# A gated two-layer attention kernel: values from transposed keys in the first attention; one product for keys and values, and a layer norm on ScalarE, in the second

**Profiler page.** The page is one execution under the profiler, slowest core; times in us unless marked ns, Lnnn a source line. Parts: engine busy times, 40 slices in busy tenths (PEclk is TensorE's granted clock), DMA queues, the critical chain, the costliest instruction groups (busy, mean ns, idle before and its releaser), DMA issues.

```text
span 796.8 us, 13109 instructions
## 1 busy us (share of the span) xinstructions
PE 666.5 (84%) x3588; PEld 546.7 (69%) x3589; DVE 599.3 (75%) x1435; ACT 388.6 (49%) x750; POOL 472.1 (59%) x428
## 2 busy tenths in 40 slices
PE   6898397988777887777886799999835999999994
PEld 5785174676555676555675678888625899999993
DVE  3786999999999999999999358899854455545540
ACT  3442575765666765666766445555510333223321
POOL 2114678766787666787677416777621555566551
PEclk9999789988889988889989799999955999999998
DMA  6522000000000000000000065656020111111120
GB/s 235 198 76 67 0 1 0 1 1 1 0 0 0 0 0 0 0 0 0 0 1 0 1 232 185 197 171 225 22 69 13 38 52 54 55 52 47 46 48 8
DMA packets 19729, 41.73 MB, mean 52 GB/s; under 512 B 4014, under 2 KB 12207, under 8 KB 19057
## 3 DMA queue, kind: packets, MB, share of 16 engines
q1 hardware_dynamic: 14400, 26.24, 10.2%
q0 software_dynamic: 3312, 8.13, 3.7%
q10 hardware_dynamic: 1984, 6.98, 2.5%
HBM read 37.14 MB, written 5.11 MB: 53 GB/s over the span
## 4 chain that ended last, share of the span: by engine, by line
PE 49%; DVE 28%; issue 13%; DMA 5%; POOL 2%; ACT 1%; DVEq 1%; SPq 0%; POOLq 0%; ACTq 0%
PE bank L1294 8%; DVE region L592 7%; DVE region L584 7%; PE bank L1160 6%; PE bank L1104 5%; PE table_dots L1280 4%; DMA region<-tokens,index_in 4%; DVE xn L347 3%; PE bank L1280 3%; PE bank L1153 3%; PE bank L1212 2%; PE bank L1043 2%; PE bank L1214 2%; DVE region L586 2%; PE bank L1194 2%
## 5 line engine op out<-in xcount | busy, mean ns | idle before, releaser
L431 POOL TENSOR_TENSOR region<-region 128x1024 f32<-128x1024 f32 x64 | 153.9, 2434 | 10.0 <-ACT region L928 10.0
L592 DVE TENSOR_TENSOR region<-region 128x1088 f32<-128x1088 f32 x64 | 156.8, 2452 | 0.0
L352 POOL TENSOR_TENSOR rstd<-ve,neg_half 128x1 f32<-128x1 f32 x71 | 39.3, 554 | 166.8 <-DVE ve L343 166.8
L901 ACT ACTIVATE region<-region,rz 128x1088 f32<-128x1088 f32 x64 | 75.2, 1201 | 64.4 <-DVE region L592 64.4
L440 POOL TENSOR_TENSOR region<-region 128x1088 f32<-128x1088 f32 x32 | 81.4, 2546 | 30.9 <-ACT region L901 30.9
L1294 PE MATMUL bank<-region 128*128 x368 | 83.4, 380 | 0.8 <-DVE region L822 0.8
L1104 PE MATMUL bank<-region 128*128 128x256 f32 x256 | 82.0, 479 | 0.8 <-DVE xs L600 0.8
L584 DVE SCALAR_TENSOR_TENSOR region<-region,table_dots 128x1024 f32<-128x1024 f32 x64 | 81.3, 1271 | 1.0 <-issue 0.8
L1153 PE MATMUL bank<-ident,region 128*128 128x128 f32 x128 | 28.2, 393 | 56.6 <-DVE region L630 56.6
L1294 PEld LDWEIGHTS bank<-region 128*128 128x128 f32 x368 | 68.1, 190 | 9.5 <-issue 1.2
L1104 PEld LDWEIGHTS bank<-region 128*128 128x128 f32 x256 | 61.9, 250 | 18.0 <-issue 6.7
(11 more groups left out here) (197 smaller groups left out, 1476.0 us busy)
## 6 DMA issues: line engine op xcount, KB each, us to landing
region<-in_w SPq DMA_DIRECT2D x32, 512.0 KB, 4.8
ctxb<-in_ctxT SPq DMA_DIRECT2D x32, 128.0 KB, 2.1
xs<-in_x SPq DMA_DIRECT2D x16, 128.0 KB, 2.3
tokens<-xs SPq DMA_DIRECT2D x16, 128.0 KB, 4.4
region<-in_demb ACTq DMA_DIRECT2D x1, 1024.0 KB, 4.9
region<-in_wup ACTq DMA_DIRECT2D x1, 1024.0 KB, 4.7
region<-in_wdn ACTq DMA_DIRECT2D x1, 1024.0 KB, 5.5
region<-in_uemb ACTq DMA_DIRECT2D x1, 1024.0 KB, 4.8
```

Of the source, the lines that this page charges most:

```text
L431: pool.tensor_tensor(grid[:, r, h, 0:HID].rearrange("p (a b) -> p a b", b=NK), simS[:, r, h * NK:h * NK + NX].unsqueeze(2).to_broadcast([P ...
L592: dve.tensor_tensor(picked[:, r, h], picked[:, r, h], grid[:, r, h], ALU.mult).then_inc(b["zz"], 1)
L901: act.activation(picked[:, q, h], picked[:, q, h], ACT.Silu, scale=rz[:, q, h:h + 1])\
```

**Timings so far.**

| quantity | value |
|---|---|
| time, median of 3 runs | 799.61 us (798.88 to 800.79) |
| span of the profiled execution | 796.8 us |
| PE / DVE / ACT / POOL busy, whole span | 666.5 / 599.3 / 388.6 / 472.1 us |
| first attention, full steps, 30 to 60 us | PE 29.82, DVE 26.75, ACT 14.43 of 30 us |
| one step there (TensorE's values product, start 39.72 to start 42.88) | 3.16 us |
| in that step, ScalarE: exponential, then biased keys | 0.37 us at 40.17, 0.62 us at 40.53 |
| second attention, full steps, 490 to 550 us | PE 59.54, DVE 55.43, ACT 33.78, POOL 44.12 of 60 us |
| one step there (start 496.26 to start 503.33 of the keys product) | 7.07 us |
| granted TensorE clock in both stretches | 1.00 |

**Computes.**

```python
# x: (16, 128, 256) float32, ctx: (16, 128, 256)
# first attention, on _layernorm(x)
trans_q = einsum('bqh,oh->bqo', proj_q, W) + b            # proj_q is ctx: "biased keys" below
att_norm = softmax(einsum('bph,bqh->bpq', proj_p, trans_q))
att_vec = einsum('bpq,bqh->bph', att_norm, proj_q)
out = relu(einsum('bph,oh->bpo', att_vec, W) + b)
x = x + tanh(g_xattn[0]) * out
...
# second attention, on audio = _layernorm(x), video = ctx
Q = elu(audio @ Wq.T + bq) + 1
K = elu(video @ Wk.T + bk) + 1
V = video @ Wv.T + bv
KV = einsum('btd,bte->bde', K, V)
attn = einsum('btd,bde->bte', Q, KV) / (Q * K.sum(axis=1)[:, None, :] + 1e-6)
out = _layernorm(audio + attn @ Wo.T + bo, gamma, beta)
x = x + tanh(g_xattn[1]) * out
```

**Modification.** In the first attention the values are no longer a product of context and W: TensorE transposes the keys that ScalarE has already biased (`tqs`) into tokens by features. As the softmax weights add up to one once divided by their sum, the bias is then in the result, so VectorE applies relu and 1/sum in one pass and the gate and the residual in a second; a third pass is dropped. The copy of the transposed x from the accumulation bank moves from VectorE to ScalarE, ahead of the biasing of the keys. In the second attention keys and values come from one product of 512 columns into one bank; the key bias, which was a product of a row of ones with the bias, is added by VectorE together with the value bias over 512 columns, and ScalarE reads the keys from there. The first layer norm of that block is applied by ScalarE as scale and shift, after it has copied `kvs`, with the shift computed on GpSimd.

```diff
@@ -156,6 +156,7 @@
         mv = sb("mv", [P, 2, 2])
         ve = sb("ve", [P, 2])
         rstd = sb("rstd", [P, 2])
+        shift = sb("shift", [P, 2])
         xn = sb("xn", [P, 2, D])
         xT = sb("xT", [P, 2, KC, P])
 
@@ -194,7 +194,7 @@
 
         at3 = 0
         audio, at3 = carve(region3, at3, T, D)
-        v_c, at3 = carve(region3, at3, 2, D + 1)
+        kv_c, at3 = carve(region3, at3, 2, 2 * D + 1)
         k1, at3 = carve(region3, at3, 2, D)
         kvs, at3 = carve(region3, at3, 2, KC, D + 1)
         q1T, at3 = carve(region3, at3, 2, KC, P)
@@ -288,6 +288,7 @@
         r_b0, r_bk, r_bv, r_bo, r_gamma, r_beta = (row(D) for _ in range(6))
         r_bgate, r_gates = row(E), row(4)
         assert col == NR
+        r_bkv = rowb[:, D:3 * D]
 
         waits_taken = sem("waits_taken")
 
@@ -369,7 +370,7 @@
             def load_a(t, q, live):
                 wait(sp, ln_bn, t - 1)
                 sp.dma_start(x_at(t), x[tile_of(t)].rearrange("a p d -> (a p) d")).then_inc(ld_x[q], 16)
-                wait(sp, a["vw"], t - 1)
+                wait(sp, a["tq"], t - 1)
                 sp.dma_start(ctxb[:, q], ctxT[tile_of(t)].rearrange("a p k n -> (a p) k n")).then_inc(ld_ca[q], 16)
                 if isinstance(t, int) and t == 0:
                     sp.dma_start(w0s, w0).then_inc(ld_w0, 16)
@@ -382,7 +383,7 @@
             def load_c(t, q, live):
                 if 0 in live:
                     if isinstance(t, int):
-                        sp.wait_ge(a["vw"], T)
+                        sp.wait_ge(a["tq"], T)
                     wait(sp, c["kv"], t - 1)
                     sp.dma_start(ctxb[:, q], ctxT[tile_of(t)].rearrange("a p k n -> (a p) k n")).then_inc(ld_cc[q], 16)
                 if 1 in live:
@@ -466,7 +467,9 @@
 
             def step_c(t, q, live):
                 if 0 in live:
-                    ln_rstd(pool, q, t, c["ve"], c["rstd"])
+                    pool.wait_ge(c["ve"], t + 1)
+                    scale_and_shift(rstd[:, q:q + 1], shift[:, q:q + 1], ve[:, q:q + 1], mv[:, q, 0:1],
+                                    c["rstd"], c["shift"], t)
                 if 6 in live:
                     pool.wait_ge(d["ve"], t - 5)
                     scale_and_shift(rstd3[:, q:q + 1], shift3[:, q:q + 1], ve3[:, q:q + 1], mv3[:, q, 0:1],
@@ -555,24 +558,19 @@
                     s = t - 4
                     dve.wait_ge(a["o"], s + 1)
                     held(dve, a["ri"], s + 1)
-                    dve.scalar_tensor_tensor(out=u_buf[:, q], in0=outA[q][:, 0:D], scalar=rsum[:, q:q + 1],
-                                             in1=r_b0, op0=ALU.mult, op1=ALU.add).then_inc(a["u"], 1)
+                    dve.tensor_scalar(u_buf[:, q], outA[q][:, 0:D], 0.0, rsum[:, q:q + 1], ALU.max, ALU.mult)\
+                       .then_inc(a["u"], 1)
                 if 0 in live:
+                    wait(dve, a["xT"], t - 1)
                     ln_apply(dve, xn[:, q], x_at(t), q, t, a["rstd"], a["xn"])
-                if 4 in live:
-                    dve.wait_ge(a["u"], s + 1)
-                    dve.tensor_scalar(r_buf[:, q], u_buf[:, q], 0.0, gate[:, 0:1], ALU.max, ALU.mult)\
-                       .then_inc(a["r"], 1)
                 if 2 in live:
                     dve.wait_ge(a["sc"], t - 1)
                     dve.tensor_reduce(nmax[:, q:q + 1], scoresA[q][:, 0:P], AX.X, ALU.max, negate=True)\
                         .then_inc(a["mx"], 1)
                 if 4 in live:
-                    dve.wait_ge(a["r"], s + 1)
-                    dve.tensor_tensor(x_at(s), x_at(s), r_buf[:, q], ALU.add).then_inc(a["x"], 1)
-                if 1 in live:
-                    dve.wait_ge(a["xT"], t)
-                    dve.tensor_copy(xT[:, 1 - q].rearrange("p k n -> p (k n)"), banks[0][:, 0:D]).then_inc(a["xTs"], 1)
+                    dve.wait_ge(a["u"], s + 1)
+                    dve.scalar_tensor_tensor(out=x_at(s), in0=u_buf[:, q], scalar=gate[:, 0:1], in1=x_at(s),
+                                             op0=ALU.mult, op1=ALU.add).then_inc(a["x"], 1)
 
             def pick(s, r, h):
 
@@ -683,9 +681,10 @@
                     dve.wait_ge(c["x"], t - 5)
                     dve.bn_stats(stats3[:, q, :], x_at(t - 6)).then_inc(ln3_bn, 1)
                 if isinstance(t, int) and t == 0:
-                    dve.memset(v_c[:, :, D:D + 1], 1.0).then_inc(c["ones"], 1)
+                    dve.memset(kv_c[:, :, 2 * D:2 * D + 1], 1.0).then_inc(c["ones"], 1)
                 if 0 in live:
                     dve.wait_ge(b["x"], t + 1)
+                    wait(dve, c["shift"], 2 * (t - 1))
                     ln_stats(dve, x_at(t), q, t + 2 * T, c["ve"])
                 if 6 in live:
                     held(dve, ln3_bn, t - 5)
@@ -702,12 +701,6 @@
                     wait(dve, c["x"], s - 1)
                     dve.tensor_tensor(res[:, q], banks[7][:, 0:D], audio[:, tile_of(s)].rearrange("p a d -> p (a d)"),
                                       ALU.add).then_inc(c["r"], 1)
-                if 0 in live:
-                    if isinstance(t, int) and t < 2:
-                        dve.wait_ge(b["xT"], T)
-                    wait(dve, c["xT"], t - 1)
-                    wait(dve, c["ab"], t - 1)
-                    ln_apply(dve, xn[:, q], x_at(t), q, t, c["rstd"], c["xn"])
                 if 4 in live:
                     dve.wait_ge(c["r"], s + 1)
                     dve.bn_stats(stats2[:, q, :], res[:, q]).then_inc(ln2_bn, 1)
@@ -715,7 +708,8 @@
                     s, r = t - 1, 1 - q
                     dve.wait_ge(c["kv"], s + 1)
                     wait(dve, c["kvm"], s - 1)
-                    dve.tensor_tensor(v_c[:, r, 0:D], banks[5][:, 0:D], r_bv, ALU.add).then_inc(c["vb"], 1)
+                    wait(dve, c["kex"], s - 1)
+                    dve.tensor_tensor(kv_c[:, r, 0:2 * D], banks[1][:, 0:2 * D], r_bkv, ALU.add).then_inc(c["vb"], 1)
                 if 4 in live:
                     s = t - 4
                     held(dve, ln2_bn, s + 1)
@@ -888,6 +882,10 @@
                                    accum_out=esum[:, q:q + 1]).then_inc(a["ex"], 1)
                 if 1 in live:
                     s, r = t - 1, 1 - q
+                    act.wait_ge(a["xT"], s + 1)
+                    wait(act, a["sc"], s - 1)
+                    act.activation(xT[:, r].rearrange("p k n -> p (k n)"), banks[0][:, 0:D], ACT.Copy)\
+                       .then_inc(a["xTs"], 1)
                     act.wait_ge(a["tq"], s + 1)
                     wait(act, a["sc"], s - 1)
                     for k in range(KC):
@@ -987,10 +985,10 @@
                     s, r = t - 1, 1 - q
                     if isinstance(t, int) and t <= 2:
                         act.wait_ge(b["sum1"], 2 * T)
-                    act.wait_ge(c["kv"], s + 1)
+                    act.wait_ge(c["vb"], s + 1)
                     wait(act, c["kvm"], s - 1)
-                    act.activation(kexp[:, r], banks[1][:, 0:D], ACT.Exp)
-                    act.activation(k1[:, r], banks[1][:, 0:D], ACT.Relu).then_inc(c["kex"], 1)
+                    act.activation(kexp[:, r], kv_c[:, r, 0:D], ACT.Exp)
+                    act.activation(k1[:, r], kv_c[:, r, 0:D], ACT.Relu).then_inc(c["kex"], 1)
                 if 2 in live:
                     s = t - 2
                     act.wait_ge(c["kvm"], s + 1)
@@ -999,6 +997,14 @@
                     for k in range(KC):
                         last = act.activation(kvs[:, q, k], banks[2 + k][:, 0:D + 1], ACT.Copy)
                     last.then_inc(c["kvms"], 1)
+                if 0 in live:
+                    if isinstance(t, int) and t < 2:
+                        act.wait_ge(b["xT"], T)
+                    held(act, c["shift"], 2 * t + 2)
+                    wait(act, c["xT"], t - 1)
+                    wait(act, c["ab"], t - 1)
+                    act.activation(xn[:, q], x_at(t), ACT.Identity, bias=shift[:, q:q + 1],
+                                   scale=rstd[:, q:q + 1]).then_inc(c["xn"], 1)
                 if 6 in live:
                     s = t - 6
                     held(act, d["shift"], 2 * s + 2)
@@ -1056,9 +1062,8 @@
                 if 2 in live:
                     s = t - 2
                     wait(pe, a["vws"], s)
-                    for k in range(KC):
-                        last = pe.matmul(banks[2][:, 0:D], ctxb[:, q, k], w0s[:, k], start=(k == 0), stop=(k == KC - 1))
-                    last.then_inc(a["vw"], 1)
+                    pe.wait_ge(a["tqs"], s + 1)
+                    transpose2(banks[2], tqs[:, q].rearrange("p k n -> p (k n)"), a["vw"])
                 if 4 in live:
                     s = t - 4
                     pe.wait_ge(a["pts"], s + 1)
@@ -1205,13 +1210,9 @@
                 if 1 in live:
                     s, r = t - 1, 1 - q
                     pe.wait_ge(ld_cc[r], loads(s, r))
-                    wait(pe, c["kex"], s)
                     wait(pe, c["vb"], s)
```

(14 more changed lines are left out.)

**Effect.** The kernel now needs 3.3% more time.

The changed kernel takes 825.61 us (median of 4 runs, 824.37 to 826.01), the kernel before took 800.2 us beside it: a ratio of 1.0328, 95% interval 1.0298 to 1.0358. It is slower by 25.4 us.

The account below looks back on a forecast made before the run. The prediction took TensorE to set the pace in both attentions, with ScalarE already at the limit in the second. It summed 799.6 + 1.5 (first attention) + 3.5 (second) = 804.6, about 804 us, range 796 to 810 us.

Parts of the forecast that it names:

- +3.5 us: Second attention: total predicted loss, +0.3 us a tile over 9 full steps and +0.15 us over 5 earlier ones.
- First attention, +1.5 us: First attention: transposes wait for ScalarE's biased keys, step about 3.3 us, +0.1 us on some 13 tiles.
- TensorE's 0.82 us less a tile in the second attention: Second attention: three TensorE pieces become one product of 1.72 us, saving 0.82 us a tile.
- The way over VectorE and ScalarE: Second attention: biasing (0.8 us with hand-overs) and layer norm (0.5 to 0.6) add 1.3 us before TensorE's next step.
- +0.3 us a tile over 9 full steps: Second attention: 1.3 us of new wait less 0.82 us saved, less about 0.15 us of slack, per full step.
- nothing beyond: Second attention: VectorE, busy 6.5 of 7.07 us, loses 0.15 to 0.3 us and has no further effect.
- 0.15 us for each of five earlier ones: Second attention: smaller loss of +0.15 us a step over 5 steps before the full ones.
- The other side: Both attentions: hand-overs hide behind TensorE, savings of 0.65 and 0.82 us on 14 tiles each, near 779 us; faster: 0.21.

**Why the prediction was right in its direction and wrong in its size.**

The prediction was slower, 804 us, 796 to 810; measured were 825.61 us. The main cause lies in the second attention: TensorE begins a step only on ScalarE's last instruction, a layer norm, and ScalarE's two layer norms stand behind the keys, which now wait for VectorE's bias pass. Moving these two instructions ahead of the keys on ScalarE, with all work unchanged, showed it: the kernel fell from 825.6 to 805.3 us. The prediction had read this path from the trace. What failed is the size of that term, +3.5 us predicted against 24.5 us measured with the second attention changed alone.

- **First attention, +1.5 us: the number came out near, by luck.** TensorE's step was to grow from 3.2 to 3.3 us, as the transposes wait for ScalarE's keys. The wait is there, but the steps grew from 3.20 to 3.52 us on the mean, and a wait of 3.4 us early on was followed by the lower clock (0.50 granted). With this part alone changed, TensorE came to the last tile's keys product 6.0 us late. The prediction's sum gave 3.23 us a step, and +0.1 us on 13 tiles is 1.3; it took 1.65 us from the transposes to the row maximum, where the trace has 1.8 to 1.9, as VectorE applies a layer norm (0.40 us) between the scores and the row maximum. Most of the 6.0 us disappeared in the overlap with the dense block, which the prediction did not consider, and the kernel took 801.44 us against 799.45: +2.0 us.
- **TensorE's 0.82 us less a tile in the second attention.** Right as work (the product of 512 columns takes 1.72 us in the chain of waits), and worth nothing.
- **The way over VectorE and ScalarE.** These prices were right: the bias pass took 0.67 to 0.69 us (predicted 0.67), the norm 0.59 us (predicted 0.5 to 0.6), and from the bias pass to TensorE's next step it was 3.0 us. The Trainium skill, "VectorE: DVE Perf Modes", section "The TRN2 errata", gives a float32 sum of two tensors (N + 151)/0.96 ns, 691 ns for 512 elements; this trace agrees, with 0.67 to 0.69 us, one operand being in an accumulation bank. The Trainium skill, "ScalarE: Activation LUTs", section "What ACT_TABLE_LOAD costs", gives an activation 186 ns + 0.833 ns an element, and about 93 ns for each scale or bias read from a tile, from which an estimate for the norm is 585 ns; the trace agrees, with 0.59 us.
- **"+0.3 us a tile over 9 full steps": this step failed.** It closed the loop over one step of TensorE and took VectorE as giving "nothing beyond". Over one step that sum comes to about 7.2 us with the measured pieces at full clock: 4.13 from the step's start to the end of the keys and values product, 0.04 to the bias pass, 3.03 to the next step. But VectorE waits for TensorE's product with Q, needs 6.71 us from there to the next bias pass, and that pass now releases TensorE: the loop closes over two steps, 5.9 + 0.1 + 6.7 + 3.0 = 15.7 us, 7.85 us each. With TensorE's waits filled by products whose result isn't read, two steps took 15.71 us, and 15.27 and 15.87 in the two pairs before.
- **The clock was taken as given.** The wait of TensorE in this loop comes to 2.28 us in every second step, and behind it the granted clock was 0.59 for 4.2 us; that costs 1.64 us more, 17.36 us for two steps. Filling the waits kept the clock up in the full steps and brought 825.6 to 819.0 us. The Trainium skill, "TensorE: Matmul & The Clock Gate", section "HAM oscillation — how this bites in real kernels", describes a kernel that comes back at the lower clock after every wait for its next tile; the trace agrees for the waits of 1.86 to 2.29 us in the full steps, while after the waits of 0.96 us between them the clock was 1.00.
- **The edges were left out.** The prediction counted full steps, and 0.15 us for each of five earlier ones. The first seven steps took 48.0 us instead of 39.4. The second attention began 7.0 us late, and 4.5 us late where only the second attention was changed. In the overlap with the dense block ScalarE applies the norm only behind its long activations, and GpSimd, which adds to that tile before it sums for the dense block, waited 2.54 us for it. The kernel before with the norm moved to ScalarE and nothing else had both: 5.5 us late, then 48.4 us for seven steps, 817.8 us in all.
- **The other side**, savings that come through to 779 us, did not occur. Even with the order on ScalarE repaired the kernel took 805.3 us, as VectorE, 93% busy (62.14 of 67 us), was then what TensorE waited for, with steps of 7.1 to 7.2 us.

**What to carry to other kernels.**

Where a buffer's release closes a loop over several engines that work in order, add the loop up over as many steps as it spans: here one step summed to 7.2 us, and the two that VectorE's stretch tied together to 15.7. Before an instruction is put on an engine that has time to spare, see what stands behind it in that engine's stream, also at the seam with the block before: half-idle ScalarE (34 of 60 us busy) released TensorE with its last instruction and had no slack at that place. Inputs that are ready early go ahead of the wait for a late one; that order alone was worth 20 us of 826. A number that comes out near can hide a loss that another block absorbed: the first attention lost 6.0 us of its own, and 2.0 reached the kernel's time.

**What the runs showed of the hardware.**

In the full steps of the second attention the clock fell behind every long wait of TensorE: 1.86 to 2.29 us of wait, then 0.57 to 0.64 granted on the mean of 4 us; 0.96 us of wait, then 1.00. The length of a wait alone does not settle it: in the kernel after, a wait of 1.85 us at 480.75 us was followed by 1.00. Added work on an engine that waits can pay: six products a step whose result isn't read, 1.58 us in all, made the kernel 6.6 us faster. Of the 8.6 us lost in the first seven steps, the filling gave back 1.6, one dip. Another dip stands there in both kernels, behind a wait of 3.46 us for ScalarE's norm, ahead of which no product was added: 0.60 granted on the mean of 4 us, in which the keys and values product took 3.20 us instead of 1.88.
